# The front of a two-expert graph network: rows transposed as fp16 halves, gate sums from halves, another order of the work ahead of counting

## The edit

Rows are no longer transposed in fp32. TensorE transposes the two fp16 halves of `y` (eight transposes of a tile in place of four), and ScalarE copies both halves to `hT` in one instruction of 1024 columns. The gate sums are taken per tile from the halves, with the gate weights scaled by a power of two and split in halves also (`gW16`): eight matmuls of eight columns per tile, in place of three sets of four fp32 matmuls of 417 columns, whose result had to be copied and transposed. `hT32` and VectorE's `low_parts_T` go. GpSimd clears only the first 1300-column slice of `C`, and a DMA copies that slice to the nine others once the first weights are in. The statistics of the layer norm stand ahead of the edge columns on ScalarE and VectorE; VectorE's edge columns and window check move behind the loop over tiles. The maximum of a bias row is taken expert by expert. The preparation of the weights of experts 1 to 3 has other places in counting. Eight half tiles run before TensorE waits for the flag and starts to count, and the other 72 are spread evenly over the groups.

In the diff, `edge_columns()` holds word for word what the lines between the wait for `edges_T` and the statistics held before, but for `ident16`, whose cast now stands behind that of `iota16`.

```diff
-    FIRST_FULL = (NCW + P - 1) // P
+
+    AHEAD = 8
     L0 = FC * len(NC)
     KT = E * NT
-    GE = G // E
     NS = (TOP_K * N + E * (P - 1)) // P
...
-            return int((g + 1) * UPER)
+            return AHEAD + (g + 1) * (UNITS - AHEAD) // G
...
+            sp.wait_ge(S["C_first"], 1)
+            sp.wait_ge(S["w_in"], 32)
+            sp.dma_start(C3[:, 1:NT, :], C3[:, 0:1, :].to_broadcast([P, NT - 1, CW])).then_inc(S["C_zero"], 16)
...
-            nc.gpsimd.memset(C.ap().bitcast(F32), 0.0).then_inc(S["C_zero"], 1)
+            nc.gpsimd.memset(C3[:, 0, :].bitcast(F32), 0.0).then_inc(S["C_first"], 1)
...
+            pool.wait_ge(S["gwmax"], 1)
+            nc.gpsimd.partition_all_reduce(gwmx[:, 1:2], gwmx[:, 0:1], P, bass.bass_isa.ReduceOp.max
+                                           ).then_inc(S["gwall"], 1)
...
+            act.wait_ge(S["edges_T"], 1)
+            for k, col in enumerate((dst_c[:], shi_c[:], nslo_c[:])):
+                nc.scalar.activation(col, ring[k][0:EP, 0:CH * G].rearrange("p (c g) -> p c g", c=CH), ACT.Copy,
+                                     scale=-1.0 if k == 2 else 1.0).then_inc(S["edge_cols"], 1)
+
+            act.wait_ge(S["gwscale"], 1)
+            nc.scalar.activation(gW16[:, :, 0, :], gW[:], ACT.Copy, scale=gsc[:, 0:1]).then_inc(S["gw_hi"], 1)
+
             def high_parts(t):
                 r = ROWS[t]
                 act.wait_ge(S["xn_ready"], t + 1)
                 nc.scalar.activation(y[0:r, 0, t, :], zt[0:r, t % 3, :], ACT.Relu).then_inc(S["h16hi_ready"], 1)
 
-            def high_parts_T(t):
+            def halves_T(t):
                 r = ROWS[t]
                 act.wait_ge(S["hT_ps"], t + 1)
-                pv = ps_z[t % 2][:, :].rearrange("p (c n) -> p c n", c=FC)[:, :, 0:r]
-                nc.scalar.activation(hT32[:, :, t * P:t * P + r], pv, ACT.Relu).then_inc(S["hT32_ready"], 1)
-                nc.scalar.activation(hT[:, 0, :, t * P:t * P + r], pv, ACT.Relu).then_inc(S["hThi_ready"], 1)
-
-            def gates_out(k):
-                n0, w = NC[k]
-                act.wait_ge(S["gates_ps"], k + 1)
-                nc.scalar.activation(gT[:, n0:n0 + w], ring[k][0:E, 0:w], ACT.Copy).then_inc(S["gT_ready"], 1)
+                nc.scalar.activation(hT[:, :, :, t * P:t * P + r],
+                                     ps_ct[t % 2].rearrange("p (a c n) -> p a c n", a=2, c=FC)[:, :, :, 0:r],
+                                     ACT.Copy).then_inc(S["hT_ready"], 1)
 
...
-                high_parts_T(t)
-                if t == 4:
-                    wr_high(0)
-            for k in range(len(NC) - 1):
-                gates_out(k)
+                halves_T(t)
+            wr_high(0)
...
                 source_rows(0)
+                r_out(0)
                 source_rows(1)
+                for r in range(1, AHEAD // 2):
+                    r_out(r)
                 for g in range(G):
                     if g + 2 < G:
                         source_rows(g + 2)
-                    if g % GE == 8 and g // GE + 1 < E:
-                        wr_high(g // GE + 1)
-                    for r in range(tiles_by(g - 1) if g else 0, tiles_by(g)):
+                    if g in (4, 15, 31):
+                        wr_high(1 + (4, 15, 31).index(g))
+                    for r in range(tiles_by(g - 1) if g else AHEAD // 2, tiles_by(g)):
                         r_out(r)
...
+            dve.wait_ge(S["ident_ready"], 2)
+            V.tensor_copy(ident16[:], ident[:]).then_inc(S["ident16_ready"], 1)
...
+            dve.wait_ge(S["consts_in"], 16 * 2)
+            V.tensor_reduce(gwmx[:, 0:1], gW[:].rearrange("p c e -> p (c e)"), AX.X, ALU.max,
+                            apply_absolute_value=True).then_inc(S["gwmax"], 1)
...
             def normalize(t):
                 r = ROWS[t]
                 if t >= 3:
-                    dve.wait_ge(S["hT_ps"], t - 2)
                     dve.wait_ge(S["h16lo_ready"], t - 2)
                 V.tensor_scalar(zt[0:r, t % 3, :], xs[0:r, t, :], mv[0:r, t, 0:1], rs[0:r, 2, t:t + 1],
...
-            def low_parts_T(t):
-                r = ROWS[t]
-                dve.wait_ge(S["hThi_ready"], t + 1)
-                V.tensor_tensor(hT[:, 1, :, t * P:t * P + r], hT32[:, :, t * P:t * P + r],
-                                hT[:, 0, :, t * P:t * P + r], ALU.subtract).then_inc(S["hTlo_ready"], 1)
...
+                V.tensor_reduce(bmax[:, e:e + 1], b0bc[:, e, :], AX.X, ALU.max, apply_absolute_value=True)
...
+            dve.wait_ge(S["gwall"], 1)
+            link(V.tensor_scalar(gwmx[:, 1:2], gwmx[:, 1:2], TINY, None, ALU.max))
+            link(V.tensor_scalar(gsc.ap().bitcast(I32)[:, 2:3], gwmx.ap().bitcast(I32)[:, 1:2], 0x7F800000, None,
+                                 ALU.bitwise_and))
+            V.tensor_scalar(gsc.ap().bitcast(I32)[:, 1:2], gsc.ap().bitcast(I32)[:, 2:3], float(-14 * EXP1), None,
+                            ALU.add)
+            V.tensor_scalar(gsc.ap().bitcast(I32)[:, 0:1], gsc.ap().bitcast(I32)[:, 2:3], -1.0, float(268 * EXP1),
+                            ALU.mult, ALU.add).then_inc(S["gwscale"], 1)
+            dve.wait_ge(S["b0bc_in"], 16 * E)
             dve.wait_ge(S["edges_cast"], 3)
-            dve.wait_ge(S["b0bc_in"], 16 * E)
-            V.tensor_reduce(bmax[:], b0bc[:], AX.X, ALU.max, apply_absolute_value=True)
             for t in range(3):
                 normalize(t)
+            dve.wait_ge(S["gw_hi"], 1)
+            V.scalar_tensor_tensor(out=gW16[:, :, 1, :], in0=gW[:], scalar=gsc[:, 0:1], in1=gW16[:, :, 0, :],
+                                   op0=ALU.mult, op1=ALU.subtract).then_inc(S["gw_lo"], 1)
             for t in range(NT):
                 low_parts(t)
-                if t >= 1:
-                    low_parts_T(t - 1)
                 if t + 3 < NT:
                     normalize(t + 3)
-                if t == 1:
+                if t == 5:
                     w0_max(0)
-                if t == 3:
+                if t == 7:
                     w0_scales(0)
-                if t == 6:
-                    wr_low(0)
-            low_parts_T(NT - 1)
-
-            dve.wait_ge(S["C_zero"], 1)
+            edge_columns()
+            wr_low(0)
+
+            dve.wait_ge(S["C_zero"], 16)
             need_slow = dve.value_load(flag_i[:], min_val=0, max_val=1)
...
-                    e, u = g // GE + 1, g % GE
-                    if e < E:
-                        if u == 4:
-                            w0_max(e)
-                        if u == 6:
-                            w0_scales(e)
-                        if u == 10:
-                            wr_low(e)
+                    if g in (1, 12, 26):
+                        w0_max(1 + (1, 12, 26).index(g))
+                    if g in (3, 14, 28):
+                        w0_scales(1 + (3, 14, 28).index(g))
+                    if g in (6, 17, 33):
+                        wr_low(1 + (6, 17, 33).index(g))
                     if g + 2 < G:
                         hots(g + 2)
                     add_counts(g)
...
-                pg = ps_a[1][:, LG:LG + NT * E].rearrange("p (t e) -> p t e", e=E)
-                V.tensor_scalar(logit[:, 0:NT - 1, :], pg[:, 0:NT - 1, :], 1.0 / HSCALE, None, ALU.mult)
-                link(V.tensor_scalar(logit[0:TAIL, NT - 1, :], pg[0:TAIL, NT - 1, :], 1.0 / HSCALE, None, ALU.mult))
-                link(V.tensor_tensor(logit[:], logit[:], gb[:].rearrange("p (o e) -> p o e", o=1
-                                                                         ).to_broadcast([P, NT, E]), ALU.add))
+                pg = ps_a[1][:, LG:LG + 2 * NT * E].rearrange("p (t b e) -> p t b e", b=2, e=E)
+                whole = NT - 1
+                V.tensor_scalar(logit[:, 0:whole, :], pg[:, 0:whole, 0, :], 1.0 / HSCALE, None, ALU.mult)
+                link(V.tensor_scalar(logit[0:TAIL, whole, :], pg[0:TAIL, whole, 0, :], 1.0 / HSCALE, None, ALU.mult))
+                V.scalar_tensor_tensor(out=logit[:, 0:whole, :], in0=pg[:, 0:whole, 1, :], scalar=1.0 / HSCALE,
+                                       in1=logit[:, 0:whole, :], op0=ALU.mult, op1=ALU.add)
+                link(V.scalar_tensor_tensor(out=logit[0:TAIL, whole, :], in0=pg[0:TAIL, whole, 1, :],
+                                            scalar=1.0 / HSCALE, in1=logit[0:TAIL, whole, :], op0=ALU.mult,
+                                            op1=ALU.add))
+                link(V.scalar_tensor_tensor(out=logit[:], in0=logit[:], scalar=gsc[:, 1:2],
+                                            in1=gb[:].rearrange("p (o e) -> p o e", o=1).to_broadcast([P, NT, E]),
+                                            op0=ALU.mult, op1=ALU.add))
...
-            pe.wait_ge(S["consts_in"], 16 * 2)
-            pe.wait_ge(S["flag_ready"], 1)
-            pe.wait_ge(S["edge_cols"], 3)
-            need_slow = pe.value_load(flag_i[:], min_val=0, max_val=1)
-
-            def gates(k, chunks=range(FC)):
-                n0, w = NC[k]
```

(115 more changed lines are left out.)

## The computation

```python
h = jnp.maximum(_layernorm(x, axis=-1), 0.0)            # mean, variance, eps 1e-5
gates = jax.nn.softmax(h @ gate_W + gate_b, axis=-1)    # 1250 x 4
top_v, top_i = jax.lax.top_k(gates, 2)
deg = segment_sum(ones, dst)
inv_deg = where(deg > 0, 1 / maximum(deg, 1), 0)[:, None]

def sage_conv(h, W_l, b_l, W_r):
    aggr = segment_sum(h[src], dst) * inv_deg
    return aggr @ W_l + b_l + h @ W_r

for e in range(4):                                      # experts
    h_e = h
    for l in range(2):                                  # layers
        h_e = relu(sage_conv(h_e, Wl[e, l], bl[e, l], Wr[e, l]))
out = x + sum_k take(h_e, top_i)[k] * top_v[k]
```

## The kernel as it stood

| what | value |
|---|---|
| time, median of 3 runs | 722.01 us |
| the profiled execution's own time, its span | 718.35 us, 716.6 us |
| TensorE, VectorE, ScalarE, GpSimd busy over the span | 87%, 63%, 44%, 29% |
| first count matmul, last count matmul starts | 55.11 us, 225.87 us |
| 100 to 150 us: TensorE, VectorE, ScalarE busy, of 50 | 48.69, 45.98, 44.58 us |
| 30 to 50 us: TensorE, VectorE, ScalarE busy, of 20 | 15.96, 19.83, 15.14 us |
| GpSimd memset of `C` (128x6500 f32), start and length | 2.25 us, 5.51 us |
| VectorE normalize, high/low and `hT` low parts of a tile, mean of one | 543, 688, 677 ns |
| VectorE maximum of a weight pair, low half of `Wr16` | 4.41, 2.35 us |
| ScalarE: `hT32`, high part of `hT`, high part of `y`, mean of one | 593, 598, 637 ns |
| waits of TensorE from 50 to 250 us, in total | 3.9 us for `hotB` by VectorE, 1.8 us for `hotB` by ScalarE, 1.2 us issue, 0.6 us `inv_bc` |
| granted TensorE clock, 0 to 270 us, 270 to 300, 300 to 330, whole span | 1.00, 0.94, 0.89, 0.968 |

### Profiler output for the unedited kernel

How to read it: one execution, slowest core, us unless ns; L and a number is a source line. 1 busy time by engine, 2 the same in 40 slices (tenths; PEclk the granted TensorE clock), 3 DMA queues, 4 the chain that set the end, 5 groups by cost and what they waited for, 6 DMA issues and landing times.

```text
span 716.6 us, 10807 instructions
## 1 busy us (share of the span) xinstructions
PE 621.8 (87%) x3391; PEld 309.2 (43%) x3391; DVE 447.9 (63%) x947; ACT 312.5 (44%) x604; POOL 208.3 (29%) x191
## 2 busy tenths in 40 slices
PE   2388999999999998978779874999999999999991
PEld 2223444444444554533334332445455554554540
DVE  6998999989883986838998971324333332332430
ACT  3669997989894225334033221232122222222220
POOL 5010100101000491437720902233423433333311
PEclk9999999999999999998979997899999999999996
DMA  7323541512313962296434363233333344243310
GB/s 230 112 78 121 179 163 58 188 60 92 140 60 107 338 85 85 78 339 242 135 97 161 123 260 107 82 110 114 124 123 128 99 137 140 94 143 112 109 60 17
DMA packets 45171, 93.73 MB, mean 131 GB/s; under 512 B 12366, under 2 KB 12878, under 8 KB 45040
## 3 DMA queue, kind: packets, MB, share of 16 engines
q1 hardware_dynamic: 31664, 47.96, 20.7%
q0 software_dynamic: 13440, 44.87, 19.0%
HBM read 64.74 MB, written 32.45 MB: 136 GB/s over the span
## 4 chain that ended last, share of the span: by engine, by line
PE 65%; DVE 14%; DMA 7%; issue 6%; POOL 2%; ACT 2%; SPq 1%; DVEq 0%; ACTq 0%; POOLq 0%
PE ring L1516 12%; PE ring L1293 9%; PE ps_z L1313 9%; PE ps_a L1547 8%; PE ps_a L1527 7%; PE ring L1454 5%; PE ps_a L1313 5%; PE ring L1411 3%; DVE h L1173 3%; POOL h L465 2%; DMA b0r<-in_L_gnn_bl_dram 2%; PE ring L1465 1%; DMA W<-in_L_gnn_Wr_dram 1%; PE ps_z L1475 1%; DVE inv_bc L1058 1%
## 5 line engine op out<-in xcount | busy, mean ns | idle before, releaser
L1454 PE MATMUL ring<-W0ab,aT 128*128 128x512 f16 (+1 forms) x360 | 83.2, 393 | 21.2 <-DVE v L1185 21.1
L1516 PE MATMUL ring<-h,csel 128*128 (+1 forms) x414 | 94.1, 382 | 0.0
L993 DVE TENSOR_SCALAR hotA<-iota,col_c 125x480 f16<-125x480 f16 x320 | 87.4, 343 | 0.0
L644 ACT ACTIVATE zt<-iota,nslo_c 125x128 f16<-125x128 f16 x256 | 80.9, 388 | 0.5 <-issue 0.5
L1293 PE MATMUL ring<-hotA,hotB 125*128 125x480 f16 x320 | 75.4, 365 | 5.7 <-DVE hotB L996 3.9
L1313 PE MATMUL ps_z<-Wr,hT 128*128 128x512 f16 (+1 forms) x312 | 74.6, 379 | 0.0
L1235 DVE SCALAR_TENSOR_TENSOR ahl<-ring,tab,ahl 128x512 f16<-128x512 f32 x23 | 17.3, 751 | 90.7 <-ACT ahl L763 90.7
L465 POOL TENSOR_TENSOR h<-h,b0r 128x512 f32<-128x512 f32 (+1 forms) x40 | 58.8, 1508 | 31.5 <-DMA h<-R_dram 31.5
L1547 PE MATMUL ps_a<-W,agT 128*128 x276 | 63.4, 379 | 3.5 <-DVE agT L1242 1.8
L1527 PE MATMUL ps_a<-W,hsel 128*128 x276 | 65.2, 387 | 0.9 <-DVE hsel L1210 0.9
L1454 PEld LDWEIGHTS ring<-W0ab,aT 128*128 128x128 f16 (+1 forms) x360 | 36.8, 103 | 67.1 <-DVE v L1185 16.9
(11 more groups left out here) (235 smaller groups left out, 912.1 us busy)
## 6 DMA issues: line engine op xcount, KB each, us to landing
W<-in_L_gnn_Wl_dram POOLq DMA_DIRECT2D x10, 1024.0 KB, 6.8
R_dram<-Rout SPq DMA_DIRECT2D x36, 256.0 KB
H_dram<-h SPq DMA_DIRECT2D x36, 256.0 KB
W<-in_L_gnn_Wr_dram POOLq DMA_DIRECT2D x6, 1024.0 KB, 9.4
b1r<-in_L_gnn_bl_dram SPq DMA_DIRECT2D x23, 256.0 KB, 3.8
h<-R_dram SPq DMA_DIRECT2D x4, 1024.0 KB
h<-R_dram SPq DMA_DIRECT2D x3, 1280.0 KB, 11.2
CT_dram<-cts SPq DMA_DIRECT2D x9, 320.0 KB, 3.4
```

The lines of the kernel that those rows point to most:

```text
L644: nc.scalar.activation(absB[:, g % 2, c, :], iota16[0:EP, 0:P], ACT.Abs, bias=nslo_c[:, c, g:g + 1]).then_inc(S["absB_ready"], 1)
L993: ins = V.tensor_scalar(hotA[:, u, c, :], iota16[0:EP, :], cols[:, c, gi], None, ALU.is_equal)
L1454: mm = T.matmul(ring[k % SLOTS][0:r, :], aT[:, b, f, t * P:t * P + r], W0(e)[:, a, f, :], start=(f == 0 and n == 0), stop=(f == FC - 1 and ...
L1516: mm = T.matmul(ring[0][:], csel[0:ROWS[s], s, :], hrow(s, b), start=False, stop=(s == NT - 1 and b == 1))
```

## Timing with the edit

New time over old: 1.0064, so slower.

The changed kernel takes 726.12 us (median of 4 runs, 725.37 to 727.51), the kernel before 721.78 us beside it (721.01 to 722.07). The ratio is 1.0064, with a 95% interval of 1.0047 to 1.0081: it is slower, by about 4.3 us, where 709.5 us were forecast. The profiled execution took 727.51 us, its span is 725.8 us.

What follows compares the result with a forecast made beforehand. Counting was taken as bound by TensorE: its first half tile 8.6 us earlier, degrees 13.3 us earlier, half a microsecond given back for gate arithmetic; 722.0 - 12.8 = 709.2, so 709.5 us, 8 in 10 between 704.5 and 715.5.

Steps and rivals of the forecast that it cites:

- Normalize at 18 us: Front: normalize starts at about 18 instead of 27.01 us, with less memset beside the cast, edge columns and bias maximum moved.
- The loop over tiles in 18.5 us: Front, after normalize: the loop loses hT's low parts, 6.7 us of VectorE, and takes 18.5 us.
- The eight half tiles ahead hide the first one-hots, and TensorE goes on bounding: Counting: TensorE keeps its 168.6 us of work; stalls and the last add shrink from 7.7 to about 6 us.
- The prediction's own counter-case: Counting: VectorE bounds with 172 us, late clearing moves its start from 55 to 58 us; about 725 us; slower given 0.04.
- a late clearing by DMA: Before counting, in the counter-case: clearing of 3.0 MB lands so late that counting starts at 58 instead of 55 us.
- The gate sums at the end, 2.96 us, go: End of counting, before the degrees: the gate sums there disappear, saving 2.96 us.
- Every start behind the degrees moves with them: After counting: everything behind the degrees moves along, 12.8 us off 722.0 us.

## Looking back

### Why the prediction was wrong

The prediction forecast 709.5 us and the first degree matmul at 217.8 us. The kernel took 726.12 us against 721.78 before, and the degrees started at 234.8 us. The miss of 17.0 us at that point has two parts. The first half tile came at 51.5 instead of 43.2 us, 8.3 us late, and from there the degrees took 183.3 instead of 174.6 us, 8.7 us more. **The main cause of the outcome: the new front ends hardly earlier than the old one (first half tile at 51.5 against 51.8 us), because VectorE waits 5.0 us for GpSimd's first all-reduce, and the new order of counting then makes the way from there to the degrees 4 us longer.** With the gate scale taken off the path of normalize, the kernel took 719.46 us (ratio to before 0.9990, where the change has 1.0064). With the old order of counting put back in the changed kernel it took 722.08 us (1.0014). With both it took 717.48 us against 720.95 us (0.9948, 0.9924 to 0.9972), so the rest of the change is a gain of about half a per cent. The degrees then started at 226.0 us: the two losses are 8.8 of the 17.0 us. The other 8.2 us are gains that the sum counted and that no kernel had, 3.5 us in the front and 4.7 us behind it.

**Normalize at 18 us: mis-sized by 5.9 us, by a wait that the sum left out.** The first half of the mechanism was right. With GpSimd's clearing cut to a tenth, the cast beside it fell from 5.83 to 0.96 us, and the edges were split 3.5 us earlier (last instruction ended at 7.85 instead of 11.35 us); statistics and their root were done by 18.4 us. But the change also put a new wait there, which the sum left out: the scale of the gate weights needs a maximum over partitions by GpSimd. VectorE had written its input by 14.5 us; the all-reduce ran at 22.88 us, after 9.07 us in which GpSimd waited for nothing that the trace shows. In all six kernels with this all-reduce at this place it ran between 22.9 and 23.6 us, also where VectorE did not wait for it. It did not follow its input either, which was ready between 12.9 and 14.5 us. What stands at a nearly constant distance ahead of it is a pair of instructions named MODIFY_POOL_CONFIG, right behind the issue of the first weights. In the changed kernel and in the kernel before they read (line, engine, operation, count, shortest, median and longest duration in ns, first and last start in us):

```profile
L445 POOLq MODIFY_POOL_CONFIG  x2: 49/49/49, 13.8 to 13.8; - x2
L435 POOLq MODIFY_POOL_CONFIG  x2: 49/49/49, 17.3 to 17.3; - x2
```

With the scale worked out later, normalize started at 19.1 us.

The Trainium skill, in "GPSIMD Engine Reference", section "Instruction dispatch", says that the first call to freshly loaded code of GpSimd pays a load of about 6 us that no profile instruction shows. The traces agree in kind and not in size: the first all-reduce ran 9.1 to 9.8 us after this pair in six kernels. That this time is the load is read from the page and not shown by a run, and why it is longer here stays open. In the kernel before, the first all-reduce came at 35.84 us, within 0.2 us of its input, and took 1.56 us where its later ones took 0.43; it stood 18.5 us behind its pair, so a load of this length had room there without anybody waiting for it.

**The loop over tiles in 18.5 us: mis-sized by 2.8 us.** It took from 23.87 to 45.20 us. VectorE waited six times, 3.1 us in all, for ScalarE's high part of a tile; the transposes now follow high and low part in a chain. The other 18.3 us are VectorE's own work: the prediction had added up that work and not the hand-over. This is read from the waits; no run was made on it.

**The eight half tiles ahead hide the first one-hots, and TensorE goes on bounding: the wrong step.** VectorE can prepare only three groups while TensorE works ahead (four slots, and the next group is asked for only behind an addition). It then stood 11.4 us. Those 10.4 us of TensorE's work had been a reserve, woven between the groups to cover VectorE. The new places of the weight preparation take three maxima of 4.4 us within the first 27 of 64 groups, where two stood there before. From 100 to 150 us VectorE was busy 48.72 of 50 us and TensorE 43.66; from 150 to 200 us TensorE 50.00. It takes both parts of the new order to starve TensorE there. From 90 us on it waited 6.3 us for one-hots in the changed kernel, 2.9 us with the half tiles ahead taken out of it, 3.2 us with them alone put into the kernel before, and 2.6 us in the kernel before. Uneven halves of a phase whose engines are near balance cost twice: an engine's slack in one half pays for nothing in the other. From the first half tile to the degrees took 183.3 us in the changed kernel, 183.5 with the scale late, and 179.2 and 179.3 in the same two kernels with the old order: 4.2 us, shown twice. Of it 3.0 us are waits for one-hots (8.7 against 5.7 us). The eight half tiles alone, in the kernel before, cost 3.2 us of this span and made it slower (723.25 against 720.38 us, ratio 1.0050). The loss has another form there: TensorE reached the half tiles of the second expert before their weights were split, stood 2.3 us, and then lost 1.7 us at a lower granted clock (0.58). The earlier weight preparation of the change removes this wait and brings the one for one-hots. Taking the eight half tiles alone out of the changed kernel did not help (725.8 us, ratio 1.0075), since VectorE then reached the early maximum before its weights had landed. So the two parts of the new order hang together, and their costs are not a sum.

The prediction's own counter-case has VectorE bound counting after the eight half tiles, with 172 us of work from a first count at 58 us, and gives about 725 us. Its mechanism is right for a part of counting only, since from 150 us TensorE bounds, and that its time is near the measured one is luck: 58 and 172 make 230 us, which is no later than the degrees of the kernel before, while in the changed kernel the first count stood at 65.6 us and the degrees 169.2 us behind it. Its other half, a late clearing by DMA, did not happen: that copy was issued at 23.73 us and landed 13.0 us later, long before counting.

**The gate sums at the end, 2.96 us, go: true, and nothing is left of it.** With the old order of counting and no gate sums the span from first half tile to degrees is 179.2 to 179.3 us, and it was 179.3 with them. Two things took their place. The gate sums had run while VectorE made its last addition and marked the counts ready; now TensorE waits 2.2 us for that mark, so from the last count to the degrees it is 3.3 instead of 5.3 us. And the first half tiles run at half pace, which takes back those 1.9 us: with the old order the first half tile and count took 4.3 us together, where they take 2.3 us at full pace. The waits for one-hots are 5.7 us in both. In the changed kernel the first twelve matmuls took 5.21 us where twelve take 2.75 us elsewhere in the same timeline. Before them TensorE had only small matmuls, down to eight columns, and then 3.5 us of nothing, waiting for the low half of the weights; in the kernel before, fp32 gate sums of 417 columns ran right up to the first half tile, and its six matmuls took 1.47 us. The granted clock of 50 to 60 us reads 1.00 (2.4 GHz) all the same; the pace is the one seen where that column reads 0.50 (1.2 GHz), as in the changed kernel with no half tiles ahead, where six such matmuls took 2.76 us at 69 us, and the durations decide. "TensorE: Matmul & The Clock Gate" of the Trainium skill, section "What's actually happening", calls half rate the default that activity releases; the durations agree with it, the granted clock of this stretch does not. No run kept TensorE busy there to test it.

Every start behind the degrees moves with them, as forecast; what the executions add or lose there, up to 5.5 us between profiles of different kernels, is left unassigned.

### What to carry to other kernels

In a phase where two engines are each busy over nine tenths of the time, independent work of the one is a reserve to be spread in front of the other's waits. Running it early makes the other engine idle now and scarce later. When work is taken off the front, look at what the new code hands to an engine that has not yet run that kind of instruction. A short instruction there can be late for reasons that its length does not show, and a value it makes should be asked for as late as its use allows. When a stage is removed from an engine's queue, ask what ran behind it unseen; here it was a hand-over of 2.2 us.

### What the runs showed of the hardware that was not expected

- GpSimd's first all-reduce over partitions ran at 22.9 to 23.6 us in six kernels, 9.1 to 9.8 us after the engine's last visible work and the MODIFY_POOL_CONFIG right behind it, with its input ready at 12.9 to 14.5 us, and took 0.38 us (0.77 in one kernel). Later ones followed their input within 0.3 us.
- VectorE's cast of 480 int32 to fp16 took 5.83 us while GpSimd cleared 6500 columns in 5.51 us, and 0.96 us while it cleared 650 columns in 0.63 us. The cast ended 0.4 us behind the memset in both cases.
- Matmuls of 512 columns ran at half pace (12 in 5.21 us) after 3.5 us without work and a stretch of 8-column and transposing matmuls, in a stretch whose granted clock reads 1.00.
